# A message-passing network on a graph: sorted edge rows scattered right-aligned, three early pieces of four, and layer 1 messages in two buffers summed by one product of 256 columns

### What does this kernel compute?

```python
h = relu(layernorm(x))
x = x + relu(h @ W_self + segment_mean(h[src], dst) @ W_neigh + b)      # layer 0
h = relu(layernorm(x))
xs = h[src]                                                             # layer 1
a = relu(concat(xs, h[dst]) @ We1 + be1)
m = sigmoid(a @ We2 + be2) * xs
m_sum, m_max = segment_sum(m, dst), segment_max(m, dst)
h2 = relu(concat(m_max, m_sum, h) @ Wn1 + bn1)
out = x + h2 @ Wn2 + bn2 + h
```

### Which lines change?

Each node now may have twelve early sources, in three pieces of four that need tiles below 16, 48 and 80. The sorted rows stay in SBUF and are scattered as rows of 64 words into a zeroed `ranked_rows` of 76 words, each shifted right so that the early sources end at word 12; records of twelve words and the seven gathers of late edges per half turn are gone, replaced by plain loads of columns 12 to 76 and of the three pieces. A POOL group has six pieces instead of five, that is 24 gathers per turn instead of 20; the groups start at turn 8 instead of 10, and 8 groups of the 49 come after layer 0. The early counts are made once for all tiles and no longer in each sort step. In layer 1 the messages lie in two buffers; one product of 256 columns adds a chunk, per slot, and the maximum is also kept per slot (256 columns) and reduced once a tile.

```diff
-EARLY = 8
-READY = (20, 52)
-GROUP_PIECES = 5
+EARLY = 12
+READY = (16, 48, 80)
+EPIECES = len(READY)
+PIECE = EARLY // EPIECES
+GROUP_PIECES = 6
...
-            def record_scatter(lo, hi):
+            def row_scatter(lo, hi):
                 for t in range(lo, hi):
                     pool.indirect_dma_start(
-                        records[:, :], bass.IndirectOffsetOnAxis(ap=rec[:, t, META:META + 1], axis=0),
-                        rec[:, t, 0:META], None).then_inc(s_recw, 16)
+                        ranked_rows[:, :], bass.IndirectOffsetOnAxis(ap=row_at[:, t, :], axis=1),
+                        rows_sb[:, t, :], None).then_inc(s_recw, 16)
...
-            def late_edges(it):
-                for h in range(2):
...
-                    for k in range(THALF):
-                        gather(runs[:, h, k, :], sorted_rows[:, :], tstage[:, h, k, 0:1], axis=1
-                               ).then_inc(s_late[h], 16)
...
-            early_rest(GROUPS_L0)
+            for g in range(GROUPS_L0, GROUPS_E):
+                early_rest(g)
...
+            def load_late(it, h):
+                sp.dma_start(runs[:, h, :, :], ranked_by_tile[:, bass.ds(it * (2 * THALF) + h * THALF, THALF), EARLY:RROW]
+                             ).then_inc(s_late[h], 16)
...
-            sp.dma_start(ranked[:, :, :], records.rearrange("(p t) w -> p t w", p=P)).then_inc(s_rank, 16)
+            for h in range(2):
+                load_late(0, h)
+            for s in range(EPIECES):
+                sp.dma_start(pieces_of[:, s * T:(s + 1) * T, :], ranked_by_tile[:, :, s * PIECE:(s + 1) * PIECE]
+                             ).then_inc(s_rank, 16)
...
-                st.done(v.tensor_scalar(first_4[:, :, :], skey[:, :, 0:PIECE], ready_key[:, 0:1], None, ALU.is_gt))
-                st.link(v.tensor_scalar(ready[:, :, :], skey[:, :, 0:EARLY], ready_key[:, 1:2], None, ALU.is_gt))
...
+            for s in range(EPIECES):
+                st.link(v.tensor_scalar(near, rows_sb[:, :, 0:EARLY], ready_key[:, s:s + 1], None, ALU.is_lt))
+                st.link(v.tensor_reduce(counted[s][:, :], near, AX.X, ALU.add))
...
-                v.tensor_reduce(chunk_max[:, :], msg[:, :, :].rearrange("p s d -> p d s"), AX.X,
-                                ALU.max).then_inc(s_cmax, 1)
...
-                v.tensor_tensor(to, run_max[:, :], chunk_max[:, :], ALU.max).then_inc(s_acc, 1)
+                return v.tensor_tensor(run_max[:, :, :], run_max[:, :, :], messages(w), ALU.max)
...
-                for k in range(SLOTS):
-                    last = pe.matmul(ps_sum[:, 0:D], ident[:, :], msg[:, k, :], start=first and k == 0, stop=False,
-                                     skip_group_check=True)
-                last.then_inc(s_msgf, 1)
+                pe.matmul(ps_sum[:, 0:SLOTS * D], ident[:, :], messages(w), start=first, stop=False,
+                          skip_group_check=True).then_inc(s_msgf, 1)
...
-                pe.transpose(ps_t[:, 0:P], cat[:, :], ident[:, :]).then_inc(l1.catT, 1)
+                for k in range(SLOTS):
+                    last = pe.matmul(ps_t[:, 0:P], ends[:, k, :], ident[:, :], start=k == 0, stop=k == SLOTS - 1)
+                last.then_inc(l1.catT, 1)
```

More of the change, by code:

```diff
@@ L118, in gnn_kernel @@
     FIRST_E = READY[0] // 2
-    GROUPS_E = -(-2 * T // GROUP_PIECES)
-    LAST_E = 2 * T - (GROUPS_E - 1) * GROUP_PIECES
+    GROUPS_E = -(-EPIECES * T // GROUP_PIECES)
     GROUPS_L0 = TPAIRS - FIRST_E
-    GROUPS_1 = T // GROUP_PIECES // 2 * 2
-    assert FULL == T - 1 and 0 < REST and GROUPS_L0 == GROUPS_E - 1
+    GROUPS_OF = [s * T // GROUP_PIECES // 2 * 2 for s in range(EPIECES)] + [GROUPS_L0 - 1]
+    assert FULL == T - 1 and 0 < REST and GROUPS_E * GROUP_PIECES == EPIECES * T and GROUPS_L0 < GROUPS_E
     assert FIRST_E % 2 == 0 and TPAIRS % 2 == 1
+    assert all(READY[s] <= 2 * (FIRST_E + GROUPS_OF[s]) for s in range(EPIECES))
     ROW = max(r for r in range(1, T * D // (PARTS * PCOLS) + 1) if E % r == 0)
@@ L227, in gnn_kernel @@
         ebuf = extra_f[:, 0:GROUP_PIECES * PROW].rearrange("p (e k w) -> p e k w", e=GROUP_PIECES, w=WROW)
-        onehot_flat = extra_f[:, 0:BINS * T]
+        rows_sb = extra_f[:, :].bitcast(I32).rearrange("p (t k) -> p t k", k=RUN)
+        near = counts_f[:, 0:T * EARLY].rearrange("p (t k) -> p t k", k=EARLY)
+        onehot_flat = counts_f[:, T * D:T * D + BINS * T]
         order_flat = counts_f[:, 0:BINS * T]
@@ L297, in gnn_kernel @@
         z = sb("z", [P, SLOTS])
-        msg = sb("msg", [P, SLOTS, D])
-        chunk_max = sb("chunk_max", [P, D])
-        run_max = sb("run_max", [P, D])
+        msg = sb("msg", [P, 2, SLOTS, D])
+        ends = sb("ends", [P, SLOTS, 2 * D])
+        run_max = sb("run_max", [P, SLOTS, D])
         win = sb("win", [P, 2, RUN], I32)
@@ L313, in gnn_kernel @@
         normed = sb("normed", [P, D])
-        node = sb("node", [P, 2, H + 2 * D + H])
-        node_id = sb("node_id", [P, 2, 1], I32)
+        node = sb("node", [P, 2, OWN + H])
         own = sb("own", [P, 4, OWN])
@@ L662, in _ @@
                     own_rows_of(j, c)
-                    record_scatter((4 + 2 * j + c) * REC_PART, min(T, (5 + 2 * j + c) * REC_PART))
+                    row_scatter((4 + 2 * j + c) * REC_PART, min(T, (5 + 2 * j + c) * REC_PART))
             own_scatter(2)
[L665 to L669, removed]
+            with in_one_block(pool, 3, FIRST_E) as j:
                 own_scatter(j)
             pool.wait_ge(s_row, 16)
[L672 to L676, removed]
-                for c in range(2):
[L678 to L684, removed]
-            early_rest(GROUPS_L0)
+            for h in range(2):
+                pool.wait_ge(s_srtw[h], 16 * TITER)
+            pool.wait_ge(s_recw, 16 * T)
+            for s in range(EPIECES):
+                for c in range(2):
+                    pool.wait_ge(s_hAw[c], 16 * (READY[s] // 2))
+                first = (FIRST_E + GROUPS_OF[s]) // 2
+                if s == 0:
+                    for c in range(2):
+                        early_gather(first, c, READY[0])
+                    first += 1
+                with in_one_block(pool, first, (FIRST_E + GROUPS_OF[s + 1]) // 2) as jj:
+                    for c in range(2):
+                        early_gather(jj, c, READY[s])
+            early_gather(TPAIRS // 2, 0, READY[-1])
+            for g in range(GROUPS_L0, GROUPS_E):
+                early_rest(g)
             with pool.If(highest_degree(pool) > RUN):
@@ L767, in load_edges @@
             def load_edges(q):
-                sp.dma_start(win[:, :, :], rows_by_two[bass.ds(q * P, P), :, 0:RUN]).then_inc(s_win, 16)
+                sp.dma_start(win[:, :, :], rows_by_two[bass.ds(q * P, P), :, :]).then_inc(s_win, 16)
             def load_nodes(t, c, n=P):
@@ L809, in _ @@
                     write_tiles(q - 6, h)
-            with in_one_block(sp, FIRST_E + 2, 6 + TITER) as q:
+            with in_one_block(sp, FIRST_E + 2, 5 + TITER) as q:
                 next_tiles(q)
@@ L815, in _ @@
                     store_early(q - 2, e)
+            next_tiles(5 + TITER)
+            for h in range(2):
+                write_tiles(TITER - 1, h, more=False)
+            for e in range(GROUP_PIECES):
+                store_early(3 + TITER, e)
             with in_one_block(sp, 6 + TITER, TPAIRS - 1) as q:
@@ L830, in _ @@
                 store_early(TPAIRS - 1, e)
-            for e in range(LAST_E):
-                store_early(TPAIRS, e)
+            for j in range(TPAIRS, FIRST_E + GROUPS_E):
+                for e in range(GROUP_PIECES):
+                    store_early(j, e)
+            for c in range(2):
+                sp.wait_ge(s_ownw[c], 16 * (T // 2))
+            sp.dma_start(ranked_f[:, :, :], own_rows.rearrange("(p t) w -> p t w", p=P)[:, :, 0:WORDS]
+                         ).then_inc(s_words, 16)
             with sp.If(highest_degree(sp) > RUN):
@@ L969, in _ @@
             st.done(v.tensor_copy(tot[:, 2:3], over[:, :]))
-            st.link(v.tensor_scalar(thr[:, :], over[:, :], float(RUN), FAR_KEY, ALU.is_gt, ALU.mult))
-            v.tensor_scalar(thr[:, :], thr[:, :], FAR_KEY + 0.5 - READY[0] * P, None, ALU.add).then_inc(s_thr, 1)
+            st.link(v.tensor_scalar(thr[:, :], over[:, :], float(RUN), -FAR_KEY, ALU.is_gt, ALU.mult))
+            v.tensor_scalar(thr[:, :], thr[:, :], (READY[0] + 1) * P - 0.5, None, ALU.add).then_inc(s_thr, 1)
             def layer_norm_relu(rows, to, scratch, n, count):
@@ L1009, in _, with sort_tiles @@
             v.wait_ge(s_thrb, 1)
[L1010 to L1014, removed]
+            for s in range(EPIECES):
+                st.done(v.tensor_scalar(ready_key[:, s:s + 1], ps_y[:, 2 * D:2 * D + 1],
+                                        float((READY[s] - READY[0]) * P), None, ALU.add))
+            def sort_tiles(tiles_at, next_at, h, count, tails):
                 st.link(v.tensor_tensor(valid[:, :, :], bc_mid(iota_run[:, :], THALF), bc(deg[:, tiles_at], RUN),
```

(79 more changed lines are left out.)

138 lines of the change are left out of this document (71 added, 67 removed).

### What did one profiled run look like?

The page is one execution under the profiler, slowest core; times in us unless marked ns, Lnnn a source line. Parts: engine busy times, 40 slices in busy tenths (PEclk is TensorE's granted clock), DMA queues, the critical chain, the costliest instruction groups (busy, mean ns, idle before and its releaser), DMA issues.

```text
span 5575.1 us, 109330 instructions
## 1 busy us (share of the span) xinstructions
PE 3661.4 (66%) x25175; PEld 3321.1 (60%) x25176; DVE 4228.9 (76%) x9019; ACT 1849.1 (33%) x3839; POOL 3683.7 (66%) x3884
## 2 busy tenths in 40 slices
PE   0000889999999999356566666666666677677770
PEld 0000888888888888355555555555565666666660
DVE  5788788888888888477777777777887778888880
ACT  6100777788887888111111111111111111111110
POOL 5242544566666666677777777777777777777766
PEclk9999999999999999555555555555555555555555
DMA  7210112444444444433333333344344444444440
GB/s 232 85 36 17 25 39 54 135 139 142 138 138 136 136 136 140 121 107 106 113 105 114 112 108 111 114 115 117 112 114 118 118 115 118 119 125 121 125 113 22
DMA packets 401432, 611.85 MB, mean 110 GB/s; under 512 B 191149, under 2 KB 274195, under 8 KB 401323
## 3 DMA queue, kind: packets, MB, share of 16 engines
q0 software_dynamic: 182688, 377.75, 24.7%
q1 hardware_dynamic: 149573, 130.11, 7.2%
q10 hardware_dynamic: 69094, 103.21, 6.0%
HBM read 470.99 MB, written 118.43 MB: 106 GB/s over the span
## 4 chain that ended last, share of the span: by engine, by line
PE 30%; POOL 27%; issue 18%; DVE 11%; ACT 5%; DMA 3%; ACTq 3%; DVEq 2%; POOLq 0%; SPq 0%; PEld 0%
POOL counts_f L573 25%; PE ps_acc L1794 10%; PE ps L1786 9%; PE ps_acc L1764 5%; ACT counts_f L1583 3%; PE ps_acc L1862 2%; DVE msg L1435 1%; DMA counts_f<-hA_table,stage 1%; DVE act_w L1424 1%; POOL out_dram L716 1%; DVE pre L1034 1%; DVE chunk_max L1440 1%; DMA counts_f<-counts_f 1%; PE ps_y L1805 1%; DVE act_w L1030 1%
## 5 line engine op out<-in xcount | busy, mean ns | idle before, releaser
L573 POOL DMA_INDIRECT counts_f<-hA_table,stage x2496 | 2364.1, 947 | 784.7 <-issue 752.8
L1764 PE MATMUL ps_acc<-msg,ident 128*128 128x64 f32 (+1 forms) x4974 | 1230.7, 427 | 1009.7 <-DVE msg L1435 1009.7
L1764 PEld LDWEIGHTS ps_acc<-msg,ident 128*128 128x128 f32 x4974 | 1116.3, 328 | 1115.6 <-DVE msg L1435 1113.9
L1583 ACT ACTIVATE counts_f<-ps 128x784 bf16<-128x784 f32 x1568 | 1270.3, 823 | 621.1 <-PE ps L1786 559.4
L1794 PE MATMUL ps_acc<-pieces_f,counts_f 128*128 128x192 bf16 x9604 | 1019.1, 246 | 2.4 <-issue 2.4
L1672 ACT ACTIVATE ps<-z,be_col 128x4 f32<-128x4 f32 x854 | 228.2, 267 | 2210.8 <-DVE z L1430 1947.2
L1418 DVE TENSOR_TENSOR pre<-counts_f,ps 128x512 f32 (+1 forms) x854 | 585.1, 685 | 478.9 <-SPq L861 307.7
L1786 PE MATMUL ps<-hot 128*128 128x196 bf16 x6272 | 819.3, 252 | 133.4 <-ACT counts_f L1583 103.9
L573 POOL DMA_INDIRECT extra_f<-hA_table,estage x780 | 740.5, 949 | 249.5 <-issue 249.5
L1794 PEld LDWEIGHTS ps_acc<-pieces_f,counts_f 128*128 128x128 bf16 x9604 | 883.5, 138 | 3.3 <-issue 2.9
L1262 DVE TENSOR_TENSOR hot<-ps_t,iota_hi 128x3136 bf16<-128x3136 bf16 x392 | 697.9, 1780 | 0.0
(11 more groups left out here) (243 smaller groups left out, 3208.2 us busy)
## 6 DMA issues: line engine op xcount, KB each, us to landing
early_rows<-extra_f SPq DMA_DIRECT2D x196, 384.0 KB, 2.7
counts_f<-early_rows ACTq DMA_DIRECT2D x98, 768.0 KB
counts_f<-hA_table,stage POOLq DMA_INDIRECT x2496
counts_f<-counts_f SPq DMA_DIRECT2D x78, 288.0 KB
own<-own_rows ACTq DMA_DIRECT2D x98, 128.0 KB
extra_f<-hA_table,estage POOLq DMA_INDIRECT x780
hA_table<-node ACTq DMA_DIRECT2D x98, 96.0 KB, 1.6
sorted_rows<-srt SPq DMA_DIRECT2D x14, 252.0 KB, 2.6
```

The lines of the kernel that those rows point to most:

```text
L573: return pool.indirect_dma_start(to, None, table, bass.IndirectOffsetOnAxis(ap=idx, axis=axis))
L1583: act.activation(counts[:, c, nodes, :].rearrange("p (b h) t -> p b (h t)", h=2), ps_pairs[g & 1][:, :].rearrange("p (b w) -> p b w", b=BA ...
L1764: return pe.matmul(ps_sum[:, 0:D], ident[:, :], rows, start=False, stop=False, skip_group_check=True)
```

### How long did it take before?

| | before |
|---|---|
| median time, us (lowest, highest of 3) | 5573.49 (5572.8, 5573.81) |
| profiled execution: its own time, its span, us | 5576.8, 5575.1 |
| busy over the span: PE, DVE, ACT, POOL, us | 3661.4, 4228.9, 1849.1, 3683.7 |
| granted TensorE clock, share of full speed: 1400 to 1950 us, 2550 to 5430 us | 1.00, 0.50 |
| 140 to 560 us (sort): DVE, POOL busy, us | 340.64, 143.62 |
| 1400 to 1950 us (layer 0): PE, DVE, POOL busy, us | 515.69, 451.16, 341.06 |
| 2550 to 3400 us (layer 1, long tiles): PE, DVE, POOL busy, us | 523.83, 631.37, 643.07 |
| 3400 to 4400 us (layer 1): PE, DVE, POOL busy, us | 661.47, 769.07, 756.72 |
| 4400 to 5430 us (layer 1, short tiles): PE, DVE, POOL busy, us | 739.82, 838.47, 767.04 |
| 5430 to 5576 us (outputs scattered): POOL busy, us | 96.71 |
| late columns gathered (L573 `counts_f`), early ones (L573 `extra_f`), chunks (L1672) | 2496, 780, 854 |
| sums: layer 1 products at L1764 and L1862, mean of one, ns | 427, 418 |

### Did it help?

The edit cost 1.3% of the run time.

The changed kernel takes 5644.5 us (median of 6 runs, 5643.47 to 5650.15) against 5573.6 us of the kernel before (6 runs of the same sessions): a ratio of 1.013, 95% interval 1.0117 to 1.0143, so 71 us slower. The profiled execution has a span of 5643.2 us. 5400 us was forecast.

What follows compares the result with a forecast made beforehand. Layer 1 was taken as bound by POOL's gathers, DVE next. From 5573 us, 246 net came off for gathers and 8 for the sort; 60 for DVE-bound tiles and 20 for loads were added: 5399, predicted 5400 (5315 to 5490).

Steps and rivals of the forecast that it cites:

- Layer 1 is bound by POOL's gathers, 1.256 us each: Layer 1 before the change: 2230 POOL gathers fill 2800 us, with only 26 us of waits for PE; DVE is next.
- 384 columns leave the late gathers, 482 us: Layer 1: four more early sources per node cut late gathers from 2496 to an estimated 2112, saving 482 us.
- 188 more gathers after layer 0 give 236 us back: Between the layers: 192 early gather columns follow layer 0 where 4 did, costing 236 us before layer 1 can start.
- Tiles of fewer than some 20 late columns become bound by DVE, which costs 85 us where it cost 26, so 60 us: Layer 1's short tiles: DVE becomes their limit, losing 85 us instead of 26, entered as 60 us added.
- about 4 us of gate wait and turns: Layer 1, per tile: allowance of about 4 us beside three early chunks, used to find which tiles DVE binds.
- A chunk's pace: Layer 1 on DVE: busy time per chunk falls from about 2.84 to about 2.55 us through one 256-column operation.
- The message's 62 us of waiting for PE go with the second buffer: Layer 1 on DVE: the second message buffer removes the 62 us of waiting for PE.
- PE's single product is off the path: Layer 1 on PE: the single product per chunk was taken to be off the path; no time was entered.
- Layer 0 just fits the four more gathers per turn, 20 us for small loads, 8 us won in the sort: Layer 0 and sort: four gathers take 5.0 of 6.6 us waits per turn; piece loads add 20 us, sort saves 8.
- The strongest case for a slower kernel that was named: Layer 0 turns missed (123 us), DVE gaining nothing and binding layer 1, loads stalling 90 us: near 5600 us; slower, chance 0.03.

### Why was the prediction wrong?

The main cause of the measured outcome: POOL's gathers stopped being the limit of layer 1, and the chain of DVE, ACT and PE, which had stood only 2.6 us per tile behind them and grew at each tile change, took the lead. In the mean a tile's gathers fell from 32.0 to 27.5 us, but its chain only from 29.4 to 29.1. Removing 352 late gathers of 1.256 us was worth 442 us to POOL, but layer 1 became only 147 us shorter, and it began 223 us later. With the gate of each tile's fourth chunk put ahead of ACT's output copy of the tile before, and nothing else changed, the kernel took 5436.68 us instead of 5644.5; so 208 of the 245 us between the forecast and the measured time hung on that order.

- *Layer 1 is bound by POOL's gathers, 1.256 us each.* Right for the kernel before: with the new layer 1 arithmetic alone it took 5589.6 us against 5576.25, so cheaper DVE and PE work brought nothing there. The shortest third of the tiles was at its chain's pace as well (25.4 us).
- *384 columns leave the late gathers, 482 us.* The count was 352, so 442 us: 40 us too much.
- *188 more gathers after layer 0 give 236 us back.* Right: layer 1 starts 223 us later, since the gathers beside layer 0 also ended 12 us sooner, and with 144 of the 192 gathers after layer 0 left out the kernel took 5469.65 us, 175 us less.
- *Tiles of fewer than some 20 late columns become bound by DVE, which costs 85 us where it cost 26, so 60 us.* This is the step that failed. That short tiles change their limit was right, the price was not. Layer 1 took 3000 us where 2144 gathers at 1.256 us take 2693: 307 us over, against 12 us over before (3147 against 3135). The term was 295 us, not 60. Tiles of the shortest third took 25.5 us each where they had taken 25.4, those of the longest third 35.2 instead of 39.0. Two things were mis-sized in the term.
  - The tile change was taken as "about 4 us of gate wait and turns", the same after as before. Above the steady pace it cost 4.2 us before and 5.3 us after in the mean, 6.2 us in a stretch with a granted clock of 0.50; 1.3 us over the 4 that were taken are 127 us over 98 tiles. The third early chunk put its sum ahead of the output product on PE, ACT's output copy waits for that product, and the next gate stands behind the copy. ACT works its list in order: the score was ready at 4039.2 us and its gate came at 4044.87. The Trainium skill says this of the engine ("PSUM — Partial Sum Buffer", section "Engine vs sequencer instructions": the queues of ScalarE, VectorE and GpSimdE are strictly first in, first out), and the trace agrees with these 5.7 us. With the output product put back behind the second chunk's sum, the kernel took 5547.42 us, 97 us less.
  - A chunk's pace was worked out from DVE's busy time (2.84 to 2.55 us; its own terms, less 0.58 and 0.21 and plus 0.42, give 2.46). The pace to use is the one that gates inside a tile show, 2.90 and 2.71 us: a gain of 0.19 us, not 0.29, and a level 0.16 us higher, over 862 chunks some 138 us of DVE time that the estimate didn't have. Both figures are upper bounds of what they cost, since the long tiles, which still waited for gathers, didn't feel them in full.
- *The message's 62 us of waiting for PE go with the second buffer.* Right (1.7 us), but the message's wait for the gate grew from 181.0 to 510.6 us.
- *PE's single product is off the path.* Wrong at the tile change: the third chunk's product of 256 columns, 1.22 us, stands ahead of the output product, and the copy and the gate wait for that. Yet the new products weren't what lost the time: with the old arithmetic and three pieces the kernel took 5949.29 us, 305 us more.
- *Layer 0 just fits the four more gathers per turn, 20 us for small loads, 8 us won in the sort.* It fits, and the 20 us, for which there was no row, didn't show. The first rows of the table were written 13 us sooner (590.8 instead of 603.5 us), so the first part won more than 8, and the last early gather beside layer 0 started 12 us sooner.

With the measured terms the sum is 5575.1 - 442 + 295 + 223 - 8 = 5643.1 us, the span being 5643.2; the 8 us are those of the last part, the scatter of `out`, which took 138.0 instead of 145.8 us. The sum closes because its terms are differences of the two traces; the causes behind them are shown by the runs. The strongest case for a slower kernel that was named (layer 0 missed by 3 us a turn, no gain on DVE with DVE binding all of layer 1, stalled loads) gave a total, 5600 us, that came near by another way. Layer 0 wasn't missed, the loads didn't stall, and DVE did gain. What bound most of layer 1 was the chain over DVE, ACT and PE, for which that case had added nothing: its 123 us, and its 90 us in place of the 20 of the sum, already give 5592.

Not tried: both orders changed at once, the kernel before with its fourth gate ahead of the copy, and fewer gathers left over after layer 0. So it is open how far the change can be brought below 5436.68 us, and how much of the 208 us the kernel before would also win.

### What carries over to other kernels?

Before work is taken from the engine in the lead, measure the next chain as a period and not as busy time: steady pace inside a tile times chunks, plus what a tile change costs from one fixed event to another. Here it stood 2.6 us per tile behind POOL in the mean, and a mean hides the ends of the range: long tiles won 3.8 us each, short ones nothing.

A loop that grows by one turn also moves everything that stands behind it in the same engine's program. Look for the work across tiles that stands behind the loop, and for the engine that waits for it with other work behind that wait.

Work that is pulled ahead must fit beside the stage that hides it: 41 of 49 groups fitted beside layer 0, and the other 8 were paid in full.

### What did the hardware show that was not expected?

A product of 256 float32 columns at a granted clock of 0.50 took 1.22 us for its two instructions, and four products of 64 columns took 1.97 us in eight instructions. The same 256 columns are thus 0.75 us cheaper in one product. But the closing product of 256 columns, which has one row of weights and adds nothing, took 1.2 us too, where one of 64 columns had taken 0.69: a product that only closes a sum isn't cheap when it is wide.

The least and the median of the gathers stayed at 940 to 949 ns in every run, with 0.41 of the transfer engines busy or 0.52, so fuller queues didn't slow their issue. But with the maximum of 256 columns some gathers took up to 1.20 us (1.01 us before), and their mean in layer 1 rose from 947 to 965 ns in the changed kernel and to 956 with the new arithmetic alone; with three pieces and the old arithmetic it stayed at 947. From the trace of the new arithmetic alone:

```profile
3057.66 0.42 DVE L1447 TENSOR_TENSOR run_max<-run_max,msg 128x256 f32<-128x256 f32 x1
3057.75 1.14 POOL L576 DMA_INDIRECT counts_f<-hA_table,stage  x1 [0.30 <-issue]
3059.20 0.94 POOL L576 DMA_INDIRECT counts_f<-hA_table,stage  x1 [0.30 <-issue]
```

Between 2800 and 3800 us of the changed kernel 99 of 784 gathers took more than 0.98 us, and 97 of these overlapped a maximum. The 70 that started about 0.1 us behind the start of one took 1.11 to 1.20 us; of the 671 that started outside the first 0.35 us of a maximum, 669 took 0.94 to 0.98. So a gather that starts just behind this operation of DVE is up to a quarter longer here. Why is not shown, and no run tested it by itself.
